# Input tiles requested one turn earlier, and the stores of V issued by GpSimd instead of SyncE

### What does this kernel compute?

```python
xn = _layernorm(x, axis=-1)
# attention
q = (hidden_states @ Wq.T).reshape(b, t, H, D)
k = (hidden_states @ Wk.T).reshape(b, t, H, D)
v = (hidden_states @ Wv.T).reshape(b, t, H, D)
q = _feature_map(q, gamma, beta)
k = _feature_map(k, gamma, beta)
q = q * D ** (-0.5)
attn = jnp.einsum('bqhd,bkhd->bhqk', q, k) ** 2
...
# feed-forward: the scale of a ternary weight is the mean of its absolute values
scale = 1.0 / jnp.clip(jnp.mean(jnp.abs(w)), 1e-05, None)
return jnp.clip(jnp.round(w * scale), -1, 1) / scale
...
x = x + _L0_attn_ref(xn, ...) + _L0_ffn_ref(xn, ...)
```

### What does the change do?

The load of the next tile, which stood behind `emit_abs(2)` in stage 1 and behind `emit_abs(3)` in stage 2, now stands at the top of the turn. The stores of the values are issued from GpSimd's queue; the wait at the end of stage 2 for those stores goes with them. Sizes, buffers and the number of transfers stay as they were.

```diff
@@ stage 1, for t in range(NT)
         slot = t % 2
+        if t + 1 < NT:
+            nslot = (t + 1) % 2
+            vf, sf = st["xf_free"][nslot]
+            b.dma("sync", xf[nslot][:], xfull[(t + 1) * 128:(t + 2) * 128, :],
+                  s_x[nslot], waits=[(cV, vf), (cS, sf)])
         pe_transposes(xnb[slot], [xnT[:, g * 512:(g + 1) * 512] for g in range(4)],
...
         emit_abs(2)
-        if t + 1 < NT:
-            nslot = (t + 1) % 2
-            vf, sf = st["xf_free"][nslot]
-            b.dma("sync", xf[nslot][:], xfull[(t + 1) * 128:(t + 2) * 128, :],
-                  s_x[nslot], waits=[(cV, vf), (cS, sf)])
...
         for h in range(H):
-            b.dma("sync", vsc[h, :, t, :], xnb[slot][:, h * 128:(h + 1) * 128],
+            b.dma("gpsimd", vsc[h, :, t, :], xnb[slot][:, h * 128:(h + 1) * 128],
                   s_kvw[slot], waits=[(cS, sck)])
         st["xnb_free"][slot] = [(s_kvw[slot], s_kvw[slot].n)]
         emit_abs(2)
@@ stage 2, for s in range(NOWN): the load of xown moves in the same way
@@ end of stage 2
-    b.wait("sync", s_ktb[0], s_ktb[1], s_kvw[0], s_kvw[1])
+    b.wait("sync", s_ktb[0], s_ktb[1])
+    b.wait("gpsimd", s_kvw[0], s_kvw[1])
```

More of the change, by code:

```diff
@@ L500, in build_nc @@
         slot = s % 2
+        if s + 1 < NOWN:
+            nslot = (s + 1) % 2
+            vf, sf = st["xf_free"][nslot]
+            b.dma("sync", xf[nslot][:], xown[(s + 1) * 128:(s + 2) * 128, :],
+                  s_x[nslot], waits=[(cV, vf), (cS, sf)])
         pe_transposes(xnb[slot], [xnT[:, g * 512:(g + 1) * 512] for g in range(4)],
@@ L507, in build_nc @@
         emit_abs(3)
[L508 to L512, removed]
         if pend[0] is not None:
```

### Where does the old version spend its time?

How to read it: one execution, slowest core, us unless ns; L and a number is a source line. 1 busy time by engine, 2 the same in 40 slices (tenths; PEclk the granted TensorE clock), 3 DMA queues, 4 the chain that set the end, 5 groups by cost and what they waited for, 6 DMA issues and landing times.

```text
span 5213.6 us, 52829 instructions; the slowest of 8 cores (5176.4 to 5213.6 us)
## 1 busy us (share of the span) xinstructions
PE 3042.2 (58%) x13416; PEld 1265.0 (24%) x13416; DVE 1847.1 (35%) x3416; ACT 1818.1 (35%) x2685; POOL 241.4 (5%) x452
## 2 busy tenths in 40 slices
PE   1555555555555555222326657777789999512889
PEld 0222222222222222111111112222334444201333
DVE  0333333333333332244433322222246666333221
ACT  0222222222222222232224445555234444353541
POOL 1000000000000000000000000000000000000000
PEclk9777777777777777656659989999899999755999
DMA  9333223322232223633231111111457776345886
GB/s 169 81 81 81 81 83 90 90 81 81 85 97 81 81 83 94 149 103 89 83 97 55 55 69 69 69 54 51 129 192 236 232 236 232 135 150 164 262 270 199
DMA packets 326545, 628.24 MB, mean 120 GB/s; under 512 B 199792, under 2 KB 207984, under 8 KB 294256
## 3 DMA queue, kind: packets, MB, share of 16 engines
q0 software_dynamic: 64512, 310.41, 20.7%
q1 hardware_dynamic: 261744, 314.46, 19.3%
HBM read 573.34 MB, written 84.93 MB: 126 GB/s over the span
## 4 chain that ended last, share of the span: by engine, by line
PE 28%; DVE 21%; DMA 19%; ACT 13%; issue 11%; SPq 5%; another core or an unknown queue 2%; DVEq 1%; ACTq 1%; POOL 0%; POOLq 0%
PE kv_ps L355 12%; DMA xf<-xfull 5%; SPq L80 4%; DMA xob<-xown 3%; PE ops L688 3%; ACT s2t L671 3%; DMA wfp<-gwt_r 3%; PE gps L892 2%; DVE s2t L673 2%; DVE kg L365 2%; PE zps L692 2%; PE sps L660 2%; DMA hgr<-hgscr 2%; ACT sgn L741 2%
## 5 line engine op out<-in xcount | busy, mean ns | idle before, releaser
L355 PE MATMUL kv_ps<-wv_sb,xnT 128*128 128x512 bf16 x2048 | 510.7, 416 | 641.7 <-DVE kg L365 641.7
L355 PE MATMUL kv_ps<-wk_sb,xnT 128*128 128x512 bf16 x2560 | 636.4, 415 | 165.5 <-DMA wv_sb<-wvt 86.8
L688 PE MATMUL ops<-s2t,vsb 128*128 128x512 bf16 x768 | 302.1, 393 | 286.2 <-DVE s2t L673 235.8
L673 DVE TENSOR_TENSOR s2t<-s2t,msk_sb 128x512 bf16<-128x512 bf16 x512 | 217.8, 425 | 628.1 <-ACT s2t L671 623.4
L355 PEld LDWEIGHTS kv_ps<-wv_sb,xnT 128*128 128x128 bf16 x2048 | 213.0, 105 | 929.3 <-issue 731.3
L671 ACT ACTIVATE s2t<-sps 128x512 bf16<-128x512 f32 x512 | 306.2, 598 | 323.5 <-PE sps L660 310.5
L355 PEld LDWEIGHTS kv_ps<-wk_sb,xnT 128*128 128x128 bf16 x2560 | 265.8, 105 | 526.9 <-issue 279.0
L892 PE MATMUL gps<-terng,xqs 128*128 128x512 bf16 x1408 | 341.0, 398 | 74.1 <-DVE ternu L760 57.7
L274 ACT ACTIVATE sgn<-wfp 128x1024 bf16<-128x1024 f32 x264 | 279.2, 1057 | 280.3 <-DMA wfp<-gwt_r 135.3
L1117 PE MATMUL dps<-dtern,hqts 128*128 128x512 bf16 x1408 | 328.8, 397 | 74.7 <-DMA hqts<-hqtd 72.1
L418 DVE COPY sgn<-tp_ps 128x512 bf16<-128x512 bf16 x96 | 40.8, 425 | 911.7 <-PE tp_ps L407 645.8
(11 more groups left out here) (138 smaller groups left out, 3537.9 us busy)
## 6 DMA issues: line engine op xcount, KB each, us to landing
wfp<-gwt_r POOLq DMA_DIRECT2D x176, 512.0 KB, 5.0
wfpt<-gwt_r POOLq DMA_DIRECT2D x88, 1024.0 KB, 6.2
wfp<-dwt_r POOLq DMA_DIRECT2D x88, 512.0 KB, 3.9
xqs<-xqsc SPq DMA_DIRECT2D x88, 512.0 KB, 4.7
wfpt<-dwt_r POOLq DMA_DIRECT2D x44, 1024.0 KB, 8.1
hqts<-hqtd SPq DMA_DIRECT2D x32, 1408.0 KB, 8.8
xf<-xfull SPq DMA_DIRECT2D x32, 1024.0 KB, 7.2
hgscr<-hgb SPq DMA_DIRECT2D x88, 256.0 KB, 2.6
```

What stands on the lines that cost most here:

```text
L355: TE(lambda e, jj=j, f=fc, w=w_sb: e.matmul(kv_ps[jj][:], xnT[:, f * 128:(f + 1) * 128], w[:, f * DM + jj * 512: f * DM + (jj + 1) * 512], ...
L673: vck = V(lambda e, bb=sb, vv=v: e.tensor_tensor(s2t[bb][:], s2t[bb][:], msk_sb[:, (vv % 16) * 512:((vv % 16) + 1) * 512], ALU.mult), wait ...
L688: TE(lambda e, sl=slot, vv=v, bb=sb, hh=h, n=NC: e.matmul(ops_[hh % 2][:], vsb[sl][:, vv * 128:(vv + 1) * 128], s2t[bb][:], start=(vv == 0 ...
```

### What were the times without the change?

| what | before |
|---|---|
| time, median of 2 runs | 5207.83 us (5193.2 to 5222.46) |
| the profiled execution | 5215.17 us, span of the slowest core 5213.6 us |
| TensorE busy | 3042.2 us (58%) |
| VectorE busy | 1847.1 us (35%) |
| ScalarE busy | 1818.1 us (35%) |
| GpSimd busy | 241.4 us (5%) |
| TensorE from 300 to 1900 us (stage 1) | 881.50 us busy, granted clock 0.77 |
| DMA share from 300 to 1900 us | 0.30 |
| `vsc` stores | 16 in a turn, 32 KB each, 3.2 us from issue to landing |
| `xf` load | one in a turn, 1024 KB, 7.2 us from issue to landing |

### Did it help?

The kernel now needs 2.2% more time.

The changed kernel takes 5325.4 us (median of 11 runs), the kernel before 5218.24 us (10 runs beside them). The ratio is 1.0217, with a 95% interval from 1.0182 to 1.0252: slower, by about 113 us (0.0217 x 5218, from 95 to 131 by the interval). That the kernel got slower is clear; whether by more than 2% is not, since the interval has 1.02 inside it. A few executions of every kernel here ran up to 3% longer with a lower TensorE clock on one die, four of the eight cores (of the two with the stores alone moved, the one of 5632.0 us); the ratios leave them out, the medians have them in. The difference is made in stage 1.

A forecast was written before the change was run, and what follows sets the result against it. Stage 1's turn was taken as one closed chain with no engine busy throughout. 13.5 + 0.5 - 9 gives 5 us more in each of 31 turns, 155 us; 5208 + 155 gives about 5363 us, range 5290 to 5470 us.

The forecast's parts named there:

- The earlier load removes about 9 us in a turn: Stage 1, ahead of the V projection: requesting the next tile a turn earlier starts the layer norm 9 us sooner.
- The stores hold up the pair of weight loads by 16 issues, and that adds 13.5 us in a turn: Stage 1, ahead of the K projection: 16 GpSimd store issues (8.59 us) delay the third weight-load pair, adding 13.5 us.
- TensorE runs colder for 0.5 us a turn: Stage 1: an allowance of 0.5 us more in each turn for a colder TensorE.
- Stage 2 adds nothing: Stage 2: the queue's order around the load hardly alters, so nothing is counted there.
- The sum, 5 us a turn and 155 us in all, to 5363 us: Stage 1: 13.5 + 0.5 - 9, 5 us more in each of 31 turns, added to 5208 us.
- The other side: Stage 1: stores do not delay weight loads, or ScalarE has slack; about 4930 us; faster by over 2% given 0.07.
- a costlier issue: Stage 1, V stores on GpSimd: each 0.1 us more per store issue adds 50 us in all.

### Why was the prediction nearly right?

The main cause of the outcome, a kernel slower by about 113 us, is an order of issues in one engine's program. The 16 stores of V, moved to GpSimd, stand ahead of a pair of weight loads there. They must wait for the copies of V and take 8.5 us to issue, so the weight pieces that ScalarE sums ahead of its next copy arrive late. TensorE then idles 11.6 us more in each turn ahead of the K projection, and the earlier load of the next tile gives back 9.5 us. With the earlier load left out and the stores alone moved, the kernel took 5613.97 us (two runs), 395 us more than before. With everything changed but those two loads put ahead of the stores, it took 4941.79 us, 5.5% less than before.

- *The earlier load removes about 9 us in a turn.* Right. TensorE's wait ahead of the V projection fell by 9.5 us a turn, and the earlier load alone, with the stores on SyncE, measured 4925.25 us, 294 us less than before by the medians and 283 us by the ratio (31 x 9.5 is 295).
- *The stores hold up the pair of weight loads by 16 issues, and that adds 13.5 us in a turn.* The mechanism was right and the size too high: TensorE's wait grew by 11.6 us. Three things make the difference. The prediction's own figures give less than it wrote: it put the second load at 1041.4 us, and 5.0 us later is 1046.4 us for the second sum, which had begun at 1033.59 us; that is 12.8 us, 0.7 less than 13.5. The turn that was read before was a short one: TensorE idled 3.18 us at that place, where the mean of stage 1 was already 4.5 us, so 1.4 us of the new wait was there before. And the pair came a little sooner: its first piece reached ScalarE 4.1 us after the issue, and the second sum followed the first without idle time, where 5.0 us had been counted from the issue of the second load. By these figures the copy of the first transposes should have come 15.4 us after the stores began, and on the mean it came 15.2 us after.
- *TensorE runs colder for 0.5 us a turn.* An allowance without a row behind it, and about right in size: the V projection's matmuls were busy 510.7 us before and 525.6 us after, 14.9 us in 32 turns, and the K and query ones 636.4 and 635.9 us. The granted clock of stage 1 was 0.78 before (20 to 2081 us) and 0.77 after (20 to 2178 us).
- *Stage 2 adds nothing.* Right: from the start of stage 2 to the end of the kernel the profiled executions took 3132.3 us before and 3128.5 us after.
- *The sum, 5 us a turn and 155 us in all, to 5363 us.* The waits say 11.6 - 9.5 + 0.5 = 2.6 us a turn. From one turn's V stores to the next it was 61.85 us on the mean before and 64.62 us after, 2.8 us more in each of 31 turns, 86 us in all. So the step that was off is the size of the new wait, by 1.9 us a turn, which is nearly 40% of the 5 us that were to be left between two large terms; the 9 us that were 9.5 made the rest. That the forecast was nevertheless within 40 us is in part luck: stage 1 grew by 97.5 us, of which 11.5 us lie ahead of its first V stores (4.9) and behind its last (6.6), where the prediction counted nothing, and the measured time grew by about 113 us to 5325 us.
- *The other side, about 4930 us, if the small stores do not hold up the weight loads or ScalarE has slack there.* It did not come, but its number was that of the kernel that removes the hold-up: 4941.79 us with the pair ahead of the stores.

The Trainium skill, page "DMA: Bandwidth & Descriptors", section "Anatomy of one DMA — SWDGE (gpsimd) path", says that a transfer's wait for a semaphore is taken by the engine that issues it, before it hands the transfer over. The traces agree: GpSimd stood for 22.53 us ahead of the first store, and the weight loads behind it in its program went out only after the stores. The same page, section "Issuing engines are not separate DMA queues", says that spreading transfers over issuing engines saves only the time that the issuing takes. The runs agree with that as well: with the weight loads put first, the stores on GpSimd gave 0.9445 of the time before, and the stores on SyncE 0.9457.

### What carries over to other kernels?

Moving a transfer to an idle engine puts it ahead of whatever that engine issues next: list what stands behind it in program order, and who needs that first. An engine that is 5% busy can still be the wrong place, if the moved transfer waits for late data; issue the transfers with early data first, then those with late data. When one change shortens one wait of a closed chain and lengthens another, read both over all turns, not from one, since the result is the small difference of the two, and test them apart: here the earlier load was worth 5.4% by itself.

### What did the runs show of the hardware?

- GpSimd issued stores of 128 rows of 256 B at 0.53 us each (8.49 us for 16), hardly slower than SyncE with 0.47 to 0.52 us (7.54 and 8.28 us for 16). The prediction had left room for a costlier issue.
- The same 512 stores made fewer packets from GpSimd. On the profile's page, the packets under 512 B fell from 199792 to 134256, which is 128 for each store, and all packets of the software queue rose from 64512 to 80896, 32 for each store. Between 300 and 1900 us a store's median from issue to landing was 3.2 us from SyncE before and 1.8 us from GpSimd after. The engine alone does not explain that: with 8 of the 16 stores back on SyncE it was 1.7 us from SyncE and 1.9 us from GpSimd.
- TensorE's granted clock from 300 to 1700 us went with the idle time of the kernels: 0.82 on all cores with the earlier load alone, 0.76 to 0.77 in the kernel before, and 0.73 on six cores (0.70 on the other two) with the stores alone moved. With the higher clock the matmuls of the V projection were not shorter: one of V took 416 ns on the mean before and 420 ns with the earlier load alone.
